# An adaLN block with causal linear attention and a mixture of experts: GpSimd's bias add before the attention norm's power, the residual's statistics in one piece at the round's head

## The edit

GpSimd's program calls `h_plus_ob(i + 1)` ahead of `power(NORM_1, i + 1)`. The statistics of the first half of the residual (`stats_x2(f, 0)`) leave the end of the round; `stats_x2` at the head of the next round now covers both halves in one call and raises the semaphore by two. The last group, outside the rounds, keeps its statistics by halves under another name.

```diff
-            def variances(kind, src, tiles):
+            def variances(kind, src, tiles, halves=1):
                 moments(kind, src, tiles)
-                V.tensor_scalar(ve[kind][:, tiles], mv[kind][:, tiles, 1], LN_EPS, None, ALU.add).then_inc(s[VE[kind]], 1)
+                V.tensor_scalar(ve[kind][:, tiles], mv[kind][:, tiles, 1], LN_EPS, None, ALU.add) \
+                    .then_inc(s[VE[kind]], halves)
...
-            def stats_x2(g, b):
-                dve.wait_ge(s["x2_ready"], g * B + b + 1)
+            def stats_x2(g):
+                dve.wait_ge(s["x2_ready"], g * B + B)
+                variances(NORM_B, x2, WHOLE, B)
+
+            def last_stats(b):
+                dve.wait_ge(s["x2_ready"], (NG - 1) * B + b + 1)
                 variances(NORM_B, x2, half(b))
...
-            def first_half_out(f):
-                add_residual(f, 0)
-                stats_x2(f, 0)
...
                 if G:
-                    stats_x2(i - 2, 1)
+                    stats_x2(i - 2)
...
                 if F and A:
-                    first_half_out(i - 1)
+                    add_residual(i - 1, 0)
...
                 if A:
                     power(NORM_2, i)
+                if NEXT:
+                    h_plus_ob(i + 1)
                 if NEXT and not first:
                     power(NORM_1, i + 1)
-                if NEXT:
-                    h_plus_ob(i + 1)
                 if G and A:
                     scatter(i - 2)
```

More of the change, by code:

```diff
@@ L1461, in _ @@
             add_residual(last, 0, True)
-            stats_x2(last, 0)
+            last_stats(0)
             tile_out(last, 2)
@@ L1466, in _ @@
             add_residual(last, 1, True)
-            stats_x2(last, 1)
+            last_stats(1)
             for b in range(B):
```

## The program it belongs to

```python
h = _layernorm(x) * (1 + ca) + sa                       # x: [2, 2048, 256]
# attention block on h
x_norm = _layer_norm(h, ln1_w, ln1_b)
Q = elu(_linear(x_norm, q_w, q_b)) + 1.0                # 64 features
K = elu(_linear(x_norm, k_w, k_b)) + 1.0
V = _linear(x_norm, v_w, v_b)
attn = _causal_linear_attn(Q, K, V)                     # num / (den + eps), causal scan
h2 = h + _linear(attn, o_w, o_b)
a = h2 + _linear(gelu(_linear(_layer_norm(h2, ln2_w, ln2_b), f1_w, f1_b)), f2_w, f2_b)
x = x + ga * a
h = _layernorm(x) * (1 + cb) + sb
# mixture of 8 experts, top 2 of a softmax gate, on h
x = x + gb * ffn(h)
```

## Baseline

| what | value |
|---|---|
| median of three runs | 872.46 us |
| the profiled execution, its own time | 872.34 us |
| its span | 870.7 us |
| granted TensorE clock, mean | 0.951 |
| TensorE busy | 774.2 us (89%) |
| VectorE busy | 623.7 us (72%) |
| ScalarE busy | 427.6 us (49%) |
| GpSimd busy | 310.1 us (36%) |
| busy in the round 207 to 250 us: TensorE, VectorE, GpSimd | 40.11, 38.38, 18.12 us |
| first half's statistics at one round's end, with aggregation and the added epsilon | 265.19 to 266.54 us |

### Its profile

The page is one execution under the profiler, slowest core; times in us unless marked ns, Lnnn a source line. Parts: engine busy times, 40 slices in busy tenths (PEclk is TensorE's granted clock), DMA queues, the critical chain, the costliest instruction groups (busy, mean ns, idle before and its releaser), DMA issues.

```text
span 870.7 us, 18750 instructions
## 1 busy us (share of the span) xinstructions
PE 774.2 (89%) x5542; PEld 711.2 (82%) x5543; DVE 623.7 (72%) x1825; ACT 427.6 (49%) x875; POOL 310.1 (36%) x272
## 2 busy tenths in 40 slices
PE   4889998989898989670899999999997999999993
PEld 2657887878787878560899999899996999999983
DVE  6779898989898987773565765786557755566674
ACT  0535645464646463700556456545554555546560
POOL 1230226262626262345222332353225322223434
PEclk8889999999999999985899999999999899999997
DMA  8500203030303032136222443344325332222534
GB/s 271 163 24 2 74 1 122 0 122 0 122 0 122 0 123 75 50 129 203 79 45 43 89 93 57 75 127 91 55 41 143 99 49 49 46 40 47 136 84 110
DMA packets 52110, 69.64 MB, mean 80 GB/s; under 512 B 7536, under 2 KB 44400, under 8 KB 52080
## 3 DMA queue, kind: packets, MB, share of 16 engines
q0 software_dynamic: 18336, 35.93, 17.7%
q1 hardware_dynamic: 33168, 32.81, 12.4%
q10 hardware_dynamic: 576, 0.54, 0.2%
HBM read 44.78 MB, written 25.53 MB: 81 GB/s over the span
## 4 chain that ended last, share of the span: by engine, by line
PE 57%; issue 14%; DVE 13%; POOL 5%; DMA 4%; ACT 2%; DVEq 1%; SPq 1%; ACTq 0%; POOLq 0%
PE ff L438 5%; PE ff L440 5%; PE ff L439 5%; PE at L769 4%; PE at L768 4%; PE at L767 4%; PE at L438 4%; PE at L440 4%; PE at L439 4%; PE yp L767 3%; PE yp L768 3%; PE yp L769 3%; POOL slots L1674 2%; DMA slots<-h,pos_u 2%; DVE stats L1044 2%
## 5 line engine op out<-in xcount | busy, mean ns | idle before, releaser
L1767 POOL DMA_INDIRECT out<-xn,tok_u x70 | 120.5, 1722 | 245.0 <-DVE xn L1564 239.0
L1543 DVE TENSOR_TENSOR act_lo<-r_ring,act_hi 128x256 fp32r<-128x256 f32 (+1 forms) x256 | 117.5, 473 | 83.6 <-ACT act_hi L974 81.4
L438 PE MATMUL ff<-xt_hi,up_hi 128*128 128x256 f32 (+3 forms) x432 | 145.1, 336 | 15.2 <-ACT act_hi L974 5.7
L973 ACT ACTIVATE r_ring<-ff,b_cur 128x256 f32<-128x256 f32 (+1 forms) x140 | 73.7, 527 | 145.4 <-PE ff L440 144.1
L440 PE MATMUL ff<-xt_hi,up_lo 128*128 128x256 f32 (+3 forms) x432 | 139.2, 322 | 0.0
L439 PE MATMUL ff<-xt_lo,up_hi 128*128 128x256 f32 (+3 forms) x432 | 139.0, 322 | 0.0
L438 PEld LDWEIGHTS ff<-xt_hi,up_hi 128*128 128x128 f32 x432 | 82.5, 191 | 31.0 <-issue 13.0
L440 PEld LDWEIGHTS ff<-xt_hi,up_lo 128*128 128x128 f32 x432 | 82.5, 191 | 5.6
L768 PE MATMUL at<-down_lo,act_hi 128*128 128x256 f32 x304 | 86.0, 283 | 0.0
L767 PE MATMUL at<-down_hi,act_hi 128*128 128x256 f32 x304 | 86.0, 283 | 0.0
L769 PE MATMUL at<-down_hi,act_lo 128*128 128x256 f32 x304 | 86.0, 283 | 0.0
(11 more groups left out here) (293 smaller groups left out, 2235.4 us busy)
## 6 DMA issues: line engine op xcount, KB each, us to landing
hob<-slots SPq DMA_DIRECT2D x72, 132.0 KB
raw_down<-in_w POOLq DMA_DIRECT2D x9, 1024.0 KB, 6.5
raw_up<-in_w POOLq DMA_DIRECT2D x9, 1024.0 KB
xa<-in_x SPq DMA_DIRECT2D x18, 256.0 KB, 4.7
out<-x SPq DMA_DIRECT2D x16, 256.0 KB
xr<-in_x SPq DMA_DIRECT2D x14, 256.0 KB, 3.9
slots<-pad_rows SPq DMA_DIRECT2D x8, 264.0 KB, 4.7
out<-xn,tok_u POOLq DMA_INDIRECT x70
```

Source lines behind the costliest of these rows:

```text
L438: pe.matmul(dst, lh, rh, start=(k == 0), stop=False)
L973: act.activation(r_ring[:, m, 0:P * width], src, ACT.Relu, bias=b1_cur[:, m:m + 1])
L1543: V.tensor_tensor(r_lo[:, m, 0:P * width], r_ring[:, m, 0:P * width], r_hi[:, m, 0:P * width].bitcast(F32), ALU.subtract).then_inc(s["r_sp ...
L1767: G_.indirect_dma_start(out.rearrange("b n d -> (b n) d"), bass.IndirectOffsetOnAxis(ap=tok_u[:, t:t + 1], axis=0), y[:, t, :], None, boun ...
```

## A guess before measuring

TensorE and VectorE were taken to bound a 43 us round in turn. Pause 12.4, less 1.2 for the head, plus about 2 for the clock, made 13.2 us saved: 859.3 us, range 853.5 to 866.

## On the chip

Faster: a run takes 1.4% less time than it did.

The changed kernel took 861.59 us (median of four runs, 858.88 to 863.21) beside 874.17 us for the kernel before (four runs, 871.77 to 876.57). The ratio is 0.9857, with a 95% interval of 0.9831 to 0.9883: 12.6 us faster. The profiled execution took 858.88 us, the shortest of the four and 2.7 us under their median. Its span is 857.3 us against 870.7, and the mean granted TensorE clock 0.958 against 0.951.

The account below looks back on a forecast made before the run.

Parts of the forecast that it names:

- The multiply beside GpSimd: VectorE's multiply by the gate at the round's end: 1.35 us saved once GpSimd's bias add starts earlier, over the statistics.
- The statistics: First half's statistics leave VectorE's stretch before the low part at the round's end: 1.35 us saved.
- a loop over GpSimd, scatter and VectorE: In each round, the scatter starts 2.2 us sooner, so this loop shortens by as much as TensorE's pause.
- The floor at ScalarE: At the boundary, ScalarE's high part ends only at 265.4, so the low part ends near 266.1 instead of 268.5.
- the power: GpSimd's power, now behind the bias add, moves from 260.15 to about 260.3: a loss of 0.1 to 0.2 us.
- my term of 12.4 us for TensorE's pause: TensorE's wait for the low part over six boundaries: 13.6 - 6 x 0.2 = 12.4 us gained.
- The clock: TensorE at half clock some 3.5 us behind the pause: 0 to 1.5 us a round may return, about 2 counted.
- The longer head: Two statistics added at the round's head, 1.0 us, mostly before the ELU's exponential arrives: 0.2 us a round charged.
- The earlier scatter: GpSimd's scatter in the round starts 2.2 us sooner; no separate gain was counted.
- The rival way: Bias add and VectorE block each other, longer head delays ELU, about 1 us a round each: 879 us; slower 0.04.

Follow-up runs that it names:

- one dose of idle work: Changed kernel plus idle VectorE work of about 1.36 us, the size of the first half's statistics, at the end of rounds 1 to 7: 861.99 us.
- two doses: Changed kernel plus idle VectorE work of about 2.7 us at the end of rounds 1 to 7: 879.71 us.

## Afterwards

### Why the prediction was right, and where it was mis-sized

**Main cause.** The changed kernel took 861.59 us instead of 874.17 because VectorE reached the low part of the next group's rows sooner at each boundary of rounds. From the start of its modulation to the low part it took 9.17 us instead of 11.11, TensorE's pause for it fell from 13.6 to 1.7 us over six boundaries, and a round of the steady loop is 40.24 us instead of 42.83. Idle work of 2.7 us put back into this stretch alone brought the stretch to 11.21 us, the pause to 13.1, the round to 42.62 and the kernel to 879.71 us, with everything else of the change kept. (4.5 us of that lie above the kernel before; they aren't explained.) Half as much idle work left the median at 861.99 us, with the round 0.67 us longer in the trace.

**The multiply beside GpSimd.** I said that the multiply of 128x512 by the gate would fall from 2.03 to 0.68 us when the bias add moves away, and that the statistics at the new place would not suffer. It takes 0.68 us, and the four bn_stats beside the bias add take 1.41 us as before. Before, the multiply started at 262.30, the bias add ended at 261.38 + 2.40 = 263.78, and the multiply ended 0.55 us later: it stood still while GpSimd worked. The Trainium skill (SBUF — State Buffer, "Summary: rules for kernel authors") states it so: with two SBUF inputs on VectorE and a GpSimd operation that reads SBUF, the second one to issue is blocked until the first is done. The trace agrees: the multiply has two SBUF inputs, was issued 0.92 us behind the bias add, and took 1.35 us longer than alone.

**The statistics.** I said that taking 1.35 us of statistics out would save about as much again. With this part alone the stretch from the modulation to the low part was 9.43 us and the kernel took 861.88 us; with GpSimd's order alone the stretch was 10.02 us and it took 864.41. Either part alone gives most of the gain, so the two don't add up: 12.2 and 9.7 us apart, 12.6 together. Beside the statistics, the order gave 0.3 us, less than the runs of one kernel differ. I hadn't predicted the parts, and my expectation of 869 us for the statistics alone, from a loop over GpSimd, scatter and VectorE of 42.3 us a round, was wrong.

**The floor at ScalarE, and the power.** I expected the high part to be the new limit, and VectorE does wait 0.82 us for it. I had the power only 0.1 to 0.2 us later. Counted from the modulation it comes 0.37 us later (252.15 - 247.77 = 4.38 us against 260.15 - 256.14 = 4.01), among other things because the small operation that ends the statistics took 0.55 us beside the bias add, where it takes 0.17 otherwise. TensorE waits 1.9 us longer for the normalised rows over the first phase, 3.1 instead of 1.2; with the power ahead of the bias add again it was 1.2. So my term of 12.4 us for TensorE's pause was too large: the pause gave 11.9, and net of the other wait 10.0 us.

**The clock.** I counted about 2 us for it. Before, the remainder of the round, from the low part's start to the next modulation, was 31.21 us in the round whose clock read 1.00 and 31.89 us on average in the three that had part of it at the lower level: 0.68 us each, 2.0 us in the three. After the change these rounds all read 1.00.

**The longer head.** I charged 0.2 us a round for the two statistics added there. From the low part's start to the ELU's maximum it is 5.0 us and was 4.6 to 4.8 in three of four rounds, so 0.2 to 0.4. Between the kernel with GpSimd's order alone and the changed one, both at the upper clock, this remainder grew from 30.57 to 31.07 us, so the whole cost may be 0.5 us a round.

**The earlier scatter.** I had it 2.2 us sooner and gave it no term of its own. Counted from the modulation it starts 1.5 us sooner (6.28 us instead of 7.80). It matters as a second limit: with the scatter held back by 2.5 us in the changed kernel, it took 868.36 us. It isn't the bulk of what was gained, since the statistics alone, with the scatter late, took 861.88 us. With GpSimd's order alone, the remainder was 0.64 us shorter than the full-clock round before (30.57 against 31.21); that fits the earlier scatter, and no run shows it by itself.

**The sum.** 13.2 us were predicted and 12.6 measured (13.4 between the two spans). In the spans the gain lies in the first phase, from the first modulation to the first gathered rows: 369.1 - 356.4 = 12.7 us, of which the four steady rounds give 10.4, 0.4 come before them and 1.9 behind. The rival way, by which the bias add and the longer head would cost more than they give (879 us), had the right places and too large prices: it put some 1 us a round on each, and 0.37 us of delay of the power and 0.2 to 0.5 us for the head were measured.

A steady round gained 2.59 us: 1.94 from the modulation to the low part, 0.51 from the clock (0.68 in three of four), and 0.14 in what is left, where 0.64 us with the earlier scatter and 0.50 us for the head nearly cancel. I had the first at no price and the second at 0.2. That the sum lies within 0.6 us of the medians, with a pause term 2.4 us too large, is therefore in part luck; the pause as the main term is not.

### What to carry to other kernels

Find the one stretch of an engine on which another engine's pause hangs, and count what in it isn't needed by the one that waits: statistics for later use, or an operation that stands still behind another engine. Work taken out there may be put in at a place where the engine would wait anyhow. Don't add the parts of such a change: each shortens the same pause, and once it is short, other limits (here ScalarE's high part and the scatter) take over.

### What the runs showed of the hardware that I had not expected

The clock didn't follow every pause. Pauses of at most 1.0 to 1.2 us at each boundary (in the runs with either part alone, or with one dose of idle work) left TensorE's granted clock at 1.00 over the 8 us from each low part's start. With pauses of 2.4 to 2.6 us it read 0.79 over the same 8 us in every second round (two doses) or in three of four (kernel before), and such rounds were 0.7 to 1.2 us longer. So the second dose of 1.36 us made a steady round 1.71 us longer, where the first made it 0.67 longer: 1.33 of the 1.71 lie in the stretch from the modulation to the low part, the rest behind it, where the clock fell. Over the whole kernel the second dose cost 17.7 us by the medians, and 6.8 of them are in the four rounds read here; where the others come from wasn't tested.

GpSimd's power of 128x4 took 1.01 us alone and 2.44 us with the statistics alone moved, where it fell beside the end of VectorE's centring and the two subtractions behind it, all with two SBUF inputs:

```profile
268.04 2.44 POOL L1660 TENSOR_TENSOR rstd<-ve,neg_half 128x4 f32<-128x4 f32 x1
```
```profile
268.28 1.29 DVE L1244 TENSOR_TENSOR act_lo<-raw_down,act_hi 128x512 fp32r<-128x512 f32 x2
```

The subtractions ended at 269.57 and the power 0.91 us later, about its time alone: here it was GpSimd that stood still.
